# Causal attention on one core: the softmax shift split by reductions, and its copy issued from ScalarE's queue

**Profiler page.** One profiled execution on the slowest core, in us unless ns is written; L12 is line 12 of the kernel. 1 busy time (PEld: TensorE's weight loads), 2 busy tenths in 40 slices (PEclk: granted clock), 3 DMA queues, 4 the chain that ended last, 5 costly groups with the idle time before them and its releaser, 6 DMA issues.

```text
span 1075.4 us, 34965 instructions
## 1 busy us (share of the span) xinstructions
PE 925.0 (86%) x12162; PEld 761.6 (71%) x12162; DVE 855.3 (80%) x1932; ACT 669.5 (62%) x1157; POOL 589.3 (55%) x496
## 2 busy tenths in 40 slices
PE   2489998889989999899999999998999999998852
PEld 1367777778777777787777777877777778776742
DVE  4256687898888888888888899898888899886742
ACT  2247566667666667676666676766666767665642
POOL 5555565656565656555656565556555656563111
PEclk9799999999999999999999999999999999999885
DMA  7876676777878777878787777788867777867352
GB/s 134 168 206 194 187 195 186 184 211 207 232 204 220 195 211 201 205 200 228 207 213 206 207 204 213 189 230 211 223 183 205 196 213 209 224 188 190 89 103 79
DMA packets 149600, 208.31 MB, mean 194 GB/s; under 512 B 33774, under 2 KB 67629, under 8 KB 149550
## 3 DMA queue, kind: packets, MB, share of 16 engines
q1 hardware_dynamic: 149550, 207.64, 72.8%
HBM read 68.19 MB, written 17.83 MB: 80 GB/s over the span
## 4 chain that ended last, share of the span: by engine, by line
PE 25%; SPq 20%; DMA 20%; DVE 18%; issue 13%; POOL 3%; DVEq 1%; ACT 0%; POOLq 0%; ACTq 0%
DMA recip_dram<-recip 11%; SPq L394 9%; DMA stack_q<-shift 8%; DVE neg_max L723 7%; SPq L403 7%; PE qk_bank L447 6%; PE st_bank L496 4%; PE s_bank L482 4%; PE pv_bank L510 3%; DVE std_eps L773 2%; PE misc_bank L543 2%; SPq L357 2%; DVE z L757 2%; DVE stats L761 2%; POOL rest L908 2%
## 5 line engine op out<-in xcount | busy, mean ns | idle before, releaser
L639 ACT ACTIVATE probs<-st_bank,key_bias 128x512 f32<-128x512 f32 x512 | 323.9, 684 | 278.5 <-PE st_bank L499 277.1
L723 DVE TENSOR_REDUCE neg_max<-s_bank 128x4 f32<-128x512 f32 x512 | 336.2, 677 | 90.2 <-PE s_bank L485 89.6
L496 PE MATMUL st_bank<-stack_q,stack_k 128*128 128x128 bf16 x2048 | 179.6, 223 | 79.1 <-DMA stack_q<-shift 79.1
L496 PEld LDWEIGHTS st_bank<-stack_q,stack_k 128*128 128x128 bf16 x2048 | 131.1, 99 | 124.6 <-issue 63.6
L482 PE MATMUL s_bank<-stack_k,stack_q 126*128 126x128 bf16 x2048 | 179.5, 221 | 4.2 <-DMA stack_k<-k_part 2.9
L510 PE MATMUL pv_bank<-probs,v_aug 128*32 128x128 f32 x4096 | 170.3, 283 | 0.7 <-DVE z L757 0.4
L908 POOL TENSOR_TENSOR rest<-proj,q_part 128x512 f32<-128x512 f32 x64 | 74.5, 1164 | 162.7 <-DVE q_part L710 162.7
L925 POOL TENSOR_TENSOR o_all<-o_all,recip_all 128x256 f32<-128x256 f32 x128 | 94.6, 742 | 108.3 <-DMA recip_all<-recip_dram 108.3
L482 PEld LDWEIGHTS s_bank<-stack_k,stack_q 126*128 126x128 bf16 x2048 | 144.7, 99 | 6.8 <-issue 5.3
L908 POOL TENSOR_TENSOR rest<-proj,k_part 128x512 f32<-128x512 f32 x64 | 74.5, 1164 | 103.2 <-DVE k_part L710 103.2
L485 PE MATMUL s_bank<-tail_qk,id_bf 128*128 128x152 bf16 x512 | 120.0, 234 | 0.0
(11 more groups left out here) (89 smaller groups left out, 2135.6 us busy)
## 6 DMA issues: line engine op xcount, KB each, us to landing
stack_q<-q_part SPq DMA_DIRECT2D x192, 256.0 KB, 4.5
stack_k<-k_part SPq DMA_DIRECT2D x192, 256.0 KB, 4.3
xT_raw<-xT SPq DMA_DIRECT2D x32, 512.0 KB, 4.3
cT_raw<-cT SPq DMA_DIRECT2D x32, 512.0 KB, 4.0
x_rows<-x SPq DMA_DIRECT2D x32, 512.0 KB, 3.6
o_all<-o_raw SPq DMA_DIRECT2D x128, 128.0 KB, 4.0
recip_all<-recip_dram SPq DMA_DIRECT2D x128, 128.0 KB, 2.6
out<-z SPq DMA_DIRECT2D x32, 512.0 KB, 3.2
```

The costliest lines, as they stand in the source:

```text
L496: pe.matmul(st_bank[c % 2][:, (h % CH) * P:(h % CH + 1) * P], stack_k[g % 2][:, h, tok(b)], stack_q[g % 2][:, h, tok(b)], start=(h % CH == ...
L639: act.activation(probs[:, c, :], st_bank[c % 2][:], ACT.Exp, bias=key_bias[:, b % RING:b % RING + 1], scale=D ** -0.5).then_inc(exp_done, 1)
L723: dve.tensor_reduce(neg_max[:, b % 2, CH * c:CH * c + CH], s_bank[c % 2][:].rearrange("p (h k) -> p h k", k=P), AX.X, ALU.max, negate=True ...
```

**Timings so far.**

| what | value |
|---|---|
| time, median of three | 1080.2 us (1075.8 to 1081.57) |
| the profiled execution, its time | 1077.25 us |
| its span | 1075.4 us |
| mean granted TensorE clock | 0.961 of full speed |
| TensorE matmul busy | 925.0 us, 86% |
| TensorE weight load busy | 761.6 us, 71% |
| VectorE busy | 855.3 us, 80% |
| ScalarE busy | 669.5 us, 62% |
| GpSimd busy | 589.3 us, 55% |
| hardware DMA queue, share of 16 engines | 72.8% |
| chain that ended last | TensorE 25%, SyncE's queue 20%, DMA 20%, VectorE 18%, issue 13% |

**Computes.**

```python
Q = relu(x @ Wq + bq); K = relu(ctx @ Wk + bk); V = relu(ctx @ Wv + bv)
scores = einsum('hbqd,hbkd->hbqk', Q_, K_) / 16 ** 0.5
# a key whose K row sums to zero, and every key after the query: -2**32 + 1
attn = softmax(scores)
out = relu((attn @ V_) @ Wo + bo)
out = x + out
return (out - mean(out)) / (std(out, ddof=1) + 1e-8)
```

**Patch.** Five things are done. The row maximum is kept with its own sign, in a float32 tile of three planes per buffer; the two bf16 parts lie in the upper halves of the second and third plane, and both are written by `tensor_reduce` with a negated output (maximum over one element, then the sum of two planes) where a cast and a subtraction stood. The lower bound of 1e-30 on the denominators, an instruction of its own on VectorE, becomes a bias of 1e-30 on the denominator rows that ScalarE adds when it evacuates the product with V. The copy of the shift into `stack_q` is issued by ScalarE instead of SyncE. In VectorE's slot the variance, the scale factors and the second bf16 part change places, the reciprocals move to the end of the slot before the one in which they stood, and GpSimd's square root moves behind its two subtractions. In SyncE's program the store of the reciprocals comes first in its slot, and their broadcasts move to the next slot.

```diff
--- before.py
+++ after.py
@@
         stack_k = [sb(f"stack_k{j}", [P, NH, GT], BF16) for j in range(2)]
         v_aug = sb("v_aug", [P, RING, NH, 2 * D])
 
-        neg_max = sb("neg_max", [P, 2, NH])
-        shift_parts = sb("shift_parts", [P, 2, 2, NH], BF16)
+        row_shift = sb("row_shift", [P, 2, 3, NH])
+        row_top = row_shift[:, :, 0, :]
+        shift_parts = row_shift[:].bitcast(BF16).rearrange("p b m (h e) -> p b m h e", e=2)[:, :, 1:3, :, 1]
         shift = sb("shift", [2 * NH, 2, P], BF16)
         key_bias = sb("key_bias", [P, RING])
         unmasked = sb("unmasked", [P, NB], BF16)
@@
         probs = sb("probs", [P, 4, CH * P])
         o_raw = [sb(f"o_raw{j}", [P, NC, GT]) for j in range(2)]
         den = sb("den", [P, 64])
-        den_ok = sb("den_ok", [P, 64])
+        den_rows = sb("den_rows", [P, CH])
+        den_guard = sb("den_guard", [P, 1])
         recip = sb("recip", [P, 64])
         o_all = [sb(f"o_all{j}", [P, KT, GT]) for j in range(2)]
         recip_all = [sb(f"recip_all{j}", [P, KT, GT]) for j in range(2)]
...
...
@@
             def slot(s):
                 n, r = s.n, s.n % G
 
+                g = (n - 14) // G
+                if r == 2 and s.has(g, NG):
+                    wait(sp, recip_done, s.groups(g + 1), True)
+                    sp.dma_start(recip_dram[g % 2].rearrange("(p t) -> p t", p=P), recip[:]).then_inc(recip_out, 16)
                 g = n // G + 1
                 t0 = s.at(g * GT, 2 * GT)
                 if r == 0 and s.has(g, NG):
                     wait(sp, x_lo_done, s.groups(g), True)
                     sp.dma_start(xT_raw[:], xT_v[:, :, bass.ds(t0, GT)]).then_inc(xT_in, 16)
-                b = n - LB - 1
-                if s.has(b, NB):
-                    wait(sp, shift_done, s.seqs(b + 1), True)
-                    sp.dma_start(stack_q[b // G % 2][SHIFT_ROW:P, :, tok(b)],
-                                 shift[:, b % 2, :]).then_inc(shift_in[b % 2], 16)
                 if r == 2 and s.has(g, NG):
                     wait(sp, c_lo_done, s.groups(g), True)
                     sp.dma_start(cT_raw[:], cT_v[:, :, bass.ds(t0, GT)]).then_inc(cT_in, 16)
@@
                 g = (n - 13) // G
                 if r == 1 and s.has(g, NG):
                     wait(sp, o_evac, s.seqs(G * (g + 1)), True)
-                    wait(sp, den_ok_done, s.groups(g), True)
+                    wait(sp, recip_done, s.groups(g), True)
                     sp.dma_start(den[:], o_raw[g % 2][D:P:2 * D, :, :]).then_inc(den_in, 16)
                 if r == 1 and s.has((n - 5) // G, NG):
                     fill_stack(s, (n - 5) // G, 1)
@@
                     for a in range(CH):
                         sp.dma_start(o_all[g % 2][P // 2 * (a % 2):P // 2 * (a % 2 + 1), a // 2, :],
                                      o_raw[g % 2][2 * D * a:2 * D * a + D, :, :]).then_inc(num_in, 16)
-                    wait(sp, recip_done, s.groups(g + 1), True)
-                    sp.dma_start(recip_dram[g % 2].rearrange("(p t) -> p t", p=P), recip[:]).then_inc(recip_out, 16)
-
+
+                g = (n - 15) // G
+                if r == 3 and s.has(g, NG):
                     wait(sp, recip_out, s.at(16 * (g + 1), 32), True)
                     wait(sp, mult_done, s.seqs(G * (g - 1)), True)
                     for a in range(CH):
@@
 
             split_x(0, Slot(0))
             act.wait_ge(bias_qk_in, 16)
+            act.wait_ge(guard_done, 1)
             act.wait_ge(w_lo_done, 4)
 
             def slot(s):
@@
                         wait(act, mult_done, s.seqs(b + 1))
                         wait(act, wo_ready, s.seqs(b - 1))
                         act.activation(o_hi[b % 2][:], o_all[b // G % 2][:, :, tok(b)], ACT.Copy).then_inc(o_hi_done, 1)
+                    b = n - LB - 1
+                    if c == 1 and s.has(b, NB):
+                        wait(act, shift_done, s.seqs(b + 1), True)
+                        act.dma_start(stack_q[b // G % 2][SHIFT_ROW:P, :, tok(b)],
+                                      shift[:, b % 2, :]).then_inc(shift_in[b % 2], 16)
                     b = n - LC - 1
                     if c == 1 and s.has(b, NB):
                         g = b // G
@@
                             wait(act, den_in, s.at(16 * (g - 1), 32))
                             wait(act, num_in, s.at(16 * CH * (g - 1), 32 * CH))
                         act.activation(o_raw[g % 2][:, :, tok(b)], pv_bank[:].rearrange("p (c t) -> p c t", c=NC),
-                                       ACT.Copy).then_inc(o_evac, 1)
+                                       ACT.Identity, bias=den_guard[:]).then_inc(o_evac, 1)
                     if c == 1 and r == 1 and s.has(n // G, NG):
                         split_c(n // G, s)
                     b = n - 1 - LV
@@
         @block.vector
         def _(dve):
             dve.wait_ge(bias_in, 16)
+            dve.wait_ge(pool_const, 1)
 
             dve.tensor_copy(bias_parts1[:, 0, :], bias_row).then_inc(bias_step, 1)
             dve.wait_ge(bias_step, 1)
@@
                 dve.wait_ge(w_hi_done, j + 1)
                 dve.tensor_tensor(w_lo[j][:], raw, w_hi[j][:].bitcast(F32), ALU.subtract).then_inc(w_lo_done, 1)
 
+            dve.wait_ge(pool_const, 7)
+            dve.tensor_reduce(den_guard[:], den_rows[:], AX.X, ALU.add).then_inc(guard_done, 1)
+
             def first_part(s):
                 u = s.n - 1
                 g, tensor, t = unit(u)
@@
             def second_part(s):
                 u = s.n - 1
                 g, tensor, t = unit(u)
-                wait(dve, rest_done, s.seqs(u + 1))
                 dve.tensor_copy(part(g, tensor, 1)[:, t, :], rest[u % 2][:]).then_inc(part2_done, 1)
 
             def row_max(s, c):
@@
                 wait(dve, s_ready, s.chunks(NC * b + c + 1))
                 if c == 0:
                     wait(dve, parts_done, s.seqs(b - 1))
-                dve.tensor_reduce(neg_max[:, b % 2, CH * c:CH * c + CH],
+                dve.tensor_reduce(row_top[:, b % 2, CH * c:CH * c + CH],
                                   s_bank[c % 2][:].rearrange("p (h k) -> p h k", k=P),
-                                  AX.X, ALU.max, negate=True).then_inc(max_done, 1)
+                                  AX.X, ALU.max).then_inc(max_done, 1)
 
             def shift_of(s):
                 b = s.n - LB
                 wait(dve, max_done, s.chunks(NC * (b + 1)))
                 wait(dve, shiftT_ready, s.seqs(b - 1))
-                dve.tensor_copy(shift_parts[:, b % 2, 0, :], neg_max[:, b % 2, :]).then_inc(part_a_done, 1)
+                dve.tensor_reduce(shift_parts[:, b % 2, 0, :], row_shift[:, b % 2, 0, :].unsqueeze(2),
+                                  AX.X, ALU.max, negate=True).then_inc(part_a_done, 1)
                 wait(dve, part_a_done, s.seqs(b + 1))
-                dve.tensor_tensor(shift_parts[:, b % 2, 1, :], neg_max[:, b % 2, :], shift_parts[:, b % 2, 0, :],
-                                  ALU.subtract).then_inc(parts_done, 1)
+                with nc.allow_low_precision(reason="a sum of two numbers, rounded once when it is written"):
+                    dve.tensor_reduce(shift_parts[:, b % 2, 1, :], row_shift[:, b % 2, 0:2, :].rearrange("p m h -> p h m"),
+                                      AX.X, ALU.add, negate=True).then_inc(parts_done, 1)
 
             def shift_rows(s):
                 b = s.n - LB - 1
@@
             def reciprocals(s, g):
                 wait(dve, den_in, s.at(16 * (g + 1), 32))
                 wait(dve, recip_done, s.groups(g))
-                dve.tensor_scalar(den_ok[:], den[:], 1e-30, None, ALU.max).then_inc(den_ok_done, 1)
-                wait(dve, den_ok_done, s.groups(g + 1))
                 wait(dve, recip_out, s.at(16 * g, 32))
-                dve.reciprocal(recip[:], den_ok[:]).then_inc(recip_done, 1)
+                dve.reciprocal(recip[:], den[:]).then_inc(recip_done, 1)
 
             def out_rest(s):
                 b = s.n - LW
@@
             def slot(s):
                 n, r = s.n, s.n % G
                 scored, shifted = s.has(n - LB, NB), s.has(n - LB - 1, NB)
-                if r == 0 and s.has((n - 20) // G, NG):
-                    variance(s, (n - 20) // G)
                 if s.has(n - 1, NB):
                     first_part(s)
                 if scored:
@@
                 if scored:
                     row_max(s, 1)
                 if s.has(n - 1, NB):
-                    second_part(s)
+                    wait(dve, rest_done, s.seqs(n))
                 if s.has(n - LW, NB):
                     out_rest(s)
+                if r == 0 and s.has((n - 20) // G, NG):
+                    variance(s, (n - 20) // G)
                 if r == 1 and s.has((n - 5) // G, NG):
                     key_masks(s, (n - 5) // G)
                 if r == 1 and s.has((n - 21) // G, NG):
                     scales(s, (n - 21) // G)
-                if r == 2 and s.has((n - 14) // G, NG):
```

(20 more changed lines are left out.)

**Forecast.** The prediction took TensorE to set the pace in three slots of four and SyncE's order in the fourth. 1080.2 - 54 - 12 + 6 gave 1020 us after rounding, range 998 to 1050.

**After the run.** The changed kernel takes 982.87 us (median of four runs, 981.25 to 985.65) against 1080.87 us before: a ratio of 0.911, 95% interval 0.907 to 0.914, or 98 us. The profiled execution took 985.65 us, with a span of 983.9 us.

What follows compares the result with a forecast made beforehand.

Steps and rivals of the forecast that it cites:

- 54 us from a wait for the shift copy: TensorE's fourth slot: becoming like the others it loses 1.81 us, over about 30 periods 54 us.
- 12 us from VectorE: VectorE's operations waiting while GpSimd computes: reductions and new order save 0.1 us a slot, 12 us over about 120 slots.
- 6 us given back: Late ScalarE evacuations that may hold TensorE up, and the later start behind GpSimd's constants: 6 us lost.
- The main cause: SyncE's queue: the shift copy sits behind four broadcasts of 2.45 us, so SyncE's order paces one slot in four.
- the size of that wait: TensorE's fourth slot: 8.91 us against 7.10 us for the other three, so 1.81 us to gain a period.
- the sentence that little of VectorE's waiting lies on TensorE's path: VectorE's cast and product mostly wait for GpSimd, but little is on TensorE's path: 0.1 us a slot.
- The slower case of the forecast: ScalarE's issue takes over a microsecond, its shift wait holds the exponentials: slots about 7.8 us, 1095 us; slower 0.06.

Runs made afterwards that it cites:

- VectorE's part alone: Changed kernel with copy, reciprocals and SyncE's order put back, leaving reductions, guard, moved scale factors, variance, second part and GpSimd's part; 1038.69 us.

**Why the prediction was wrong: the wait was sized from its shortest period, and VectorE's waiting was thought to lie beside TensorE's path.**

The forecast was 1020 us: 54 us from a wait for the shift copy, 12 us from VectorE, 6 us given back. It came to 982.9 us, 98 us below the 1080.9 before.

**The main cause was named rightly.** Once in four slots TensorE waited for the small copy of the softmax shift, because SyncE's one queue first issued the numerator copies, stored the reciprocals, waited for that store and issued four broadcasts. This slot averaged 9.45 us before and 6.88 after, 2.57 of the 2.99 us that a period of four slots lost. With only the wait for the store and the broadcasts put behind the copy, nothing else changed, the slot fell to 7.04 us; with only the copy moved to ScalarE's queue, to 6.93 us.

**The step that failed first is the size of that wait.** It was read as 1.81 us from a single period, 8.91 us against the mean of its neighbours, 7.10. Over 24 periods this slot averaged 9.45 us (8.91 to 10.43; the one read was the shortest), and the slot to compare it with is the undisturbed one of 6.88 us. 2.57 instead of 1.81 us makes 23 us over the forecast's 30 periods. In the traces the span fell by 91.5 us where the forecast's terms add up to 60: the long slot gave 77 us over 30 periods instead of 54, the other three slots 13 where 12 were put down to VectorE, and the ends gained 3 where 6 were given back.

**The second is the sentence that little of VectorE's waiting lies on TensorE's path.** It was so only as long as the wait for the copy was there, in which VectorE caught up. With the copy moved alone the time fell by 37 us and not by the 54 allowed for: two other slots of the period grew from 7.29 and 6.88 us to 7.97 and 7.71 us, with VectorE busy for 7.71 and 7.25 us of them. When VectorE's part of the change was added to that, the time fell from 1043.2 to 994.7 us. VectorE's part alone, with the wait still there, gained 42 us: it ended the long slot of VectorE, so the chain in SyncE's queue started about a microsecond sooner and the long slot shrank from 9.45 to 8.47 us. So the copy's new queue and VectorE's part are worth about 40 us each alone, and all the remedies together bring TensorE to 124.73 busy us of 125, which neither does alone (118.57 and 118.20). Sized by the slots of the kernel before, VectorE's stalls looked like 0.42 us a period (7.17, 7.29 and 6.88 us against 7.06, 6.88 and 6.98), 13 us over 30 periods; that the forecast's 12 us came close to this was luck, since its reason for the small term was wrong.

**What VectorE's waits are.** Small operations of VectorE took as long as GpSimd's subtraction beside them: a cast of 16 elements a partition 1.87 us, ending 0.03 us after GpSimd's 2.38 us instruction; a product of 4 elements a partition 2.17 us, ending with GpSimd's too. This holds throughout the kernel before: the 34 casts of the maxima that began while GpSimd had an instruction in work averaged 1572 ns and ended 29 to 36 ns after it, the other 94 averaged 175 ns. The Trainium skill, "SBUF — State Buffer", section "Who interferes with whom", says that VectorE and GpSimd share a pair of SBUF ports under an exclusive lock, that casts, `tensor_scalar` and operations with two SBUF inputs can need it, and that on trn2 `tensor_reduce` never does. The traces agree: the reduction in place of the cast averages 174 ns against 546, and of the 256 new reductions the 178 that began beside a GpSimd instruction took as long, 182 ns, as the other 78. The others became cheaper by a new place and not by a new form: the product fell from 1748 to 162 ns, since it now runs before the cast that lets GpSimd go on; the lower bound on the denominators, moved to the end of a slot and otherwise unchanged, from 1030 to 192 ns. In their new places none of these began while GpSimd had an instruction in work. The same section says that the order of issue decides who blocks; in the long casts above GpSimd's instruction had come first, and no run was made for the opposite order.

**Which of VectorE's edits counts.** With the reciprocals and broadcasts moved but the casts kept, the casts still averaged 548 ns, and three of the four slots stood at TensorE's pace; the one slot that was long, 7.81 us, holds the scale factors (product 1754 ns). That points to the moved scale factors as the largest part of what VectorE's edits brought there. It is not shown: in the period read, the chain into that slot also passes casts of 1.25 and 0.53 us and GpSimd's square root, whose place changed too, and the slot holds the moved reciprocals (553 ns) and the lower bound. None of these edits was tried by itself.

**The 6 us given back for ScalarE were not needed, and the copy's move was not either.** ScalarE spends 0.62 us on issuing the copy, and its evacuation of the product with V waits about 0.6 us behind it, but TensorE waits for that evacuation only 3.0 us in all. With everything else of the change in place and the copy back in SyncE's queue the kernel took 983.2 us, against 982.9 with it. The Trainium skill, "DMA: Bandwidth & Descriptors", section "Issuing engines are not separate DMA queues", says that DMAs of different engines run on the same 16 DMA engines and that issuing from several saves only the sequencer's time to initiate them; this pair of runs agrees. With the old order the second queue did save more than that, 37 us, since the copy no longer stood behind SyncE's wait for the stored reciprocals. The slower case of the forecast, 7.8 us in every slot and 1095 us, did not come: it asked for an issue of over a microsecond. (Four such slots are 1.0 us more than the 30.20 us period that was read, so about 1110 us rather than 1095.)

**What the order was worth.** The largest single part was the order: the reciprocals computed a slot earlier, stored first and broadcast a slot later took 73 us off by themselves, the copy's move 37, VectorE's part 42. The broadcasts moved alone gave 42 us, some 30 less. In that run SyncE's queue and DMAs still hold 30% of the chain, mostly the numerator copies, the store of the reciprocals and their broadcasts, against 14% with the earlier reciprocals; the lower bound's wait went with them as well. What each of the two is worth was not tried.

**What stays open.** VectorE's part with the copy on ScalarE's queue but the old order stayed 11.8 us above the whole change. The third slot of its period was 7.18 us against 6.98, and its chain puts 11% of the span on the copy's transfer, against 5% for the whole change; in that slot, in which SyncE issues the numerator copies, the transfer took 4.23 us from issue to its last packet against 3.22. Why it lands later was not tried.

**What to carry to other kernels.**

When one wait in a period is removed, an engine that caught up during it can become the next limit, as VectorE did here: before adding up terms, take the slowest engine's own time per period, waits on other engines' ports included, and compare it with the pace that is hoped for. Average a periodic stall over all its periods before sizing it, and measure it against the shortest slot. In an in-order DMA queue, put a transfer that the next step needs ahead of any wait for a round trip; here that did as much as a queue of its own (1040.9 against 1043.2 us).

**What the runs showed of the hardware that was not expected.**

With only the copy moved, a VectorE instruction on 4 elements a partition that started 0.24 us after a GpSimd subtraction of 2.39 us lasted 2.17 us, until that subtraction had ended; in the changed kernel, with no GpSimd instruction beside it, it averages 162 ns. For the whole kernel such waits were most of the 144.7 us by which VectorE's busy time fell, so a high busy share (80% before) did not mean that much work. A DMA issued by ScalarE kept its queue for 0.62 us (median 622 ns), about as long as on SyncE (691 ns). The evacuation with its new bias averaged 689 ns where the plain copy of the same shape took 599 ns, at no cost in time here.
